# The second layer of a two-layer language-model tower rebuilt: slots of two heads on array tiles, rotation by swap copies, the product that keeps the top 16 on VectorE

## The chip, the cores and the metric

One core of a Trainium2 chip runs one program that computes the whole tower. The metric is the device time in microseconds of that core, from the first to the last instruction with what lies around it; lower is better. Everything is float32.

## The reference

Token ids (16 sequences of 512) are looked up in a table of width 128. Layer 0 adds a four-thread GRU with windowed attention and then a product-key expert layer; neither is touched. Layer 1, which the change rebuilds, is cut here to what it computes:

```python
# branch a: attention, 8 heads of 64, rotary embedding on q and k
xn = layernorm(h);  xn = xn / norm(xn) * sqrt(128) * gamma
q, k, v = split(xn @ w_qkv)                       # each 512 wide
q, k = rope(q), rope(k)                           # x*cos + rot(x)*sin
h = h + softmax(q @ k.T / 8) @ v @ w_out
# branch f: top-16 attention, 8 heads of 16
x = layernorm(h);  x = x + depthwise_conv3(x) + pos_b
q, k, v = split(x @ qkv_w.T + qkv_b)              # each 128 wide
# per head and query: the 16 largest logits of 512, softmax over these, times v
h = h + concat_heads(out) @ wo_w.T + wo_b
```

## The kernel before

`layer0` ends with all rows of the hidden state in memory. `layer1` then treats the 16 sequences one after the other. A sequence has 32 units (`UNITS`): 4 chunks of 128 queries by 8 heads. `walk` writes out, for each engine, the order of its tasks for each of the 32 steps of a sequence; a task of branch f runs `UNITS + F_LAG` = 42 units behind branch a, so while sequence s is in branch a, its predecessor is in branch f. `rounds` runs the first two sequences and the last ones written out, the rest in a loop of two.

A unit of branch a: `a_s` (TensorE, scores 128x512 into one of three rotating banks `SC`), `a_m` (VectorE, the row maximum), `a_e` (ScalarE, the exponential with its sum), `a_turn` (TensorE, four transposes into bank `AT`), `a_ev` (ScalarE, copy to `a_pt`), `a_v` (TensorE, four products with the values into `AO`). After 8 heads the chunk ends: `a_n` scales, `a_end1` transposes, `a_end2` multiplies with `w_out`, `a_h` adds the residual into `h1`.

A unit of branch f: `f_sc` (scores; `k_f` holds a copy of k per head with the other heads' rows zero, so all 128 rows are used), then on VectorE `f_max1`, `f_strike1`, `f_max2` and a second strike (8 largest values found and struck out, twice), `f_e_` (ScalarE, exponential), `f_mask` (VectorE, one operation that compares and multiplies, so that only struck places stay), `f_turn`, `f_ev`, `f_v` into `FO`, and the ends `f_n`, `f_end1`, `f_end2`, `f_h`.

Between the units stand "pieces". For branch a, one sequence ahead: two normalisations (`norm_a1` to `norm_a4`, `squares_a`, `scale_a1` to `scale_a3`), `turn_a`, 16 projections `project(j, w)` (q, q with swapped pairs, k, k with swapped pairs, for 4 head pairs), each multiplied on VectorE by its cosine or sine table (`rotate`) and added up on GpSimd (`rope_adds`), and 4 projections of v. For branch f: `norm_f1`, `norm_f2`, `turn_f`, `convolve`, `f_q`, `f_k` (eight ScalarE writes), `f_vals`. All the pieces share the one bank `R`. GpSimd also makes `h_f` (`residual_f`), once a sequence.

Each engine works in its written order, and waits on semaphores.

## Time and profile before

| | us |
|---|---|
| median of 3 runs (lowest, highest) | 8802.37 (8785.19, 8821.44) |
| span of the profiled execution | 8782.5 |
| TensorE busy in the span | 7318.8 (83%) |
| VectorE busy | 6654.6 (76%) |
| ScalarE busy | 3807.2 (43%) |
| GpSimd busy | 4344.1 (49%) |

The profile is of one execution; its own time beside the span isn't given, and the span lies just under the lowest of the three times. Busy shares are means over the whole program, whose first 5516 us belong to layer 0 and are bound otherwise; layer 1 has to be read from its own stretch. PE is TensorE's matmul part and PEld its weight load, DVE is VectorE, ACT ScalarE, POOL GpSimd, SP SyncE; DVEq and the like are an engine's sequencer.

### The profile page before, as it was taken

To read this page: it belongs to the slowest core of one execution; us is meant where nothing else is said; L and a number is where in the kernel's file an instruction comes from. 1 tells how busy PE (TensorE), PEld (TensorE's weight loads), DVE (VectorE), ACT (ScalarE), POOL (GpSimd) and SP (SyncE) were. 2 spreads that over 40 slices of the span, in tenths; PEclk is the share of its full clock that TensorE was granted. 3 is DMA by queue.
4 is the path that set the end of the run, shared out by engine and by line. 5 is a ranking of instruction groups with operands and counts; after the bars stand their busy time and mean duration, and the time that the engine had idled before them with its cause. 6 is when DMAs were issued, how large, how long until landed. Compare 5 with 4: busy or idle time off the path is not lost. (4 is left out here: it accounts for less than half of the span.)

```text
span 8782.5 us, 150117 instructions
## 1 busy us (share of the span) xinstructions
PE 7318.8 (83%) x43392; PEld 6312.4 (72%) x43392; DVE 6654.6 (76%) x30393; ACT 3807.2 (43%) x11122; POOL 4344.1 (49%) x4445
## 2 busy tenths in 40 slices
PE   7888888788878878878778784689999999889997
PEld 7787787777777777777777774366666666666675
DVE  5777777777777777777777775377788878878888
ACT  3444444444444444444444442244444444444443
POOL 2777777777777777777777777200000000000000
PEclk7676776777777777777777776799999999999998
DMA  2333333333333333333333333000000000000000
GB/s 63 103 103 104 103 104 104 101 104 102 103 103 103 104 102 103 104 102 103 104 103 104 103 102 103 26 3 3 5 3 4 3 4 5 3 4 4 5 2 3
DMA packets 240514, 574.51 MB, mean 65 GB/s; under 512 B 71216, under 2 KB 106032, under 8 KB 239536
## 3 DMA queue, kind: packets, MB, share of 16 engines
q0 software_dynamic: 198656, 541.33, 21.4%
q1 hardware_dynamic: 41136, 25.90, 1.0%
q14 instruction: 555, 4.55, 0.2%
q8 instruction: 167, 2.74, 0.1%
HBM read 558.56 MB, written 8.39 MB: 65 GB/s over the span
## 5 line engine op out<-in xcount | busy, mean ns | idle before, releaser
L392 POOL DMA_INDIRECT rows<-experts_dram,idx_of x4096 | 3988.9, 974 | 1269.9 <-issue 1249.4
L546 PE MATMUL S<-rows,weights_diag_of 128*128 128x128 f32 x6144 | 1014.6, 342 | 322.6 <-ACT weights_diag_of L706 316.0
L942 DVE CUSTOM_DVE_ANT_0 rows<-rows,q_tok_of 128x128 f32<-128x128 f32 x4096 | 969.0, 286 | 364.3 <-DMA rows<-experts_dram,idx_of 363.9
L546 PEld LDWEIGHTS S<-rows,weights_diag_of 128*128 128x128 f32 x6144 | 986.0, 256 | 349.4 <-ACT weights_diag_of L706 315.7
L442 PEld LDWEIGHTS nr_bank<-h_t_of,w_hh 128*128 128x128 f32 x8192 | 1069.4, 209 | 217.9 <-DVE h_t_of L839 176.1
L442 PE MATMUL nr_bank<-h_t_of,w_hh 128*128 128x16 f32 x8192 | 1063.4, 272 | 149.1 <-DVE h_t_of L839 148.3
L706 ACT ACTIVATE weights_diag_of<-ident,val 128x128 f32<-128x128 f32 x3072 | 918.1, 389 | 30.3 <-DVE val L957 30.3
L1531 ACT ACTIVATE a_p<-SC,a_nmax 128x512 f32<-128x512 f32 x512 | 352.9, 689 | 1326.7 <-DVE a_nmax L1661 1326.7
L1318 POOL TENSOR_TENSOR q_t_seq<-q_t_seq,turned 128x512 f32<-128x512 f32 x64 | 80.9, 1264 | 1513.4 <-DVE turned L1631 1383.4
L1667 DVE MAX8 top_a<-SC 128x8 f32<-128x512 f32 x512 | 357.4, 698 | 470.9 <-PE SC L1453 454.7
L1407 PEld LDWEIGHTS AO<-v_a_seq,a_pt 128*128 128x128 f32 x4096 | 563.7, 203 | 198.3 <-issue 185.7
L442 PE MATMUL z_bank<-h_t_of,w_hh 128*128 128x16 f32 x4096 | 614.0, 284 | 0.0
L1464 PE MATMUL FO<-v_f_seq,f_pt 128*128 128x17 f32 x4096 | 568.4, 272 | 14.6 <-ACT f_pt L1553 14.6
L442 PEld LDWEIGHTS z_bank<-h_t_of,w_hh 128*128 128x128 f32 x4096 | 579.9, 218 | 0.0
L1464 PEld LDWEIGHTS FO<-v_f_seq,f_pt 128*128 128x128 f32 x4096 | 550.5, 208 | 39.6 <-ACT f_pt L1553 33.6
L1398 PE MATMUL SC<-k_t_seq,q_t_seq 128*128 128x512 f32 x1024 | 561.1, 632 | 11.8 <-issue 10.1
L637 ACT ACTIVATE tr<-r_in 128x64 f32<-128x64 f32 x512 | 131.8, 257 | 974.9 <-DVE r_in L820 974.9
L1407 PE MATMUL AO<-v_a_seq,a_pt 128*128 128x64 f32 x4096 | 547.9, 280 | 2.0 <-ACT a_pt L1537 2.0
L1453 PE MATMUL SC<-k_f_seq,q_f_seq 128*128 128x512 f32 x1024 | 547.3, 617 | 0.0
L1323 POOL TENSOR_TENSOR k_t_seq<-turned 64x512 f32<-64x512 f32 x128 | 161.4, 1261 | 579.2 <-DVE turned L1631 570.1
L1537 ACT COPY a_pt<-AT 128x512 f32<-128x512 f32 x512 | 300.4, 587 | 230.8 <-PE AT L1421 230.7
L1547 ACT ACTIVATE f_e<-SC,f_nmax 128x512 f32<-128x512 f32 x512 | 354.6, 693 | 100.6 <-DVEq L1678 98.5
(219 smaller groups left out, 14901.7 us busy)
## 6 DMA issues: line engine op xcount, KB each, us to landing
rows<-experts_dram,idx_of POOLq DMA_INDIRECT x4096
pe_rows<-pe_dram SPq DMA_DIRECT2D x64, 64.0 KB, 1.9
hidden<-h_of SPq DMA_DIRECT2D x64, 64.0 KB
h_a_seq<-hidden SPq DMA_DIRECT2D x16, 256.0 KB, 2.8
out<-f_out SPq DMA_DIRECT2D x16, 256.0 KB, 2.3
w_qkv<-qkv_dram SPq DMA_DIRECT2D x1, 1280.0 KB, 5.4
emb<-tok_w_dram,tile_ids POOLq DMA_INDIRECT x64, 2.5
rope<-rope_dram SPq DMA_DIRECT2D x1, 1024.0 KB, 7.9
```

The lines of the kernel that those rows point to most:

```text
L392: pool.indirect_dma_start(out=rows[:, j, :], out_offset=None, in_=d["experts"], in_offset=bass.IndirectOffsetOnAxis(ap=idx[par][:, j:j + 1 ...
L442: m = pe.matmul(out[:, k * B:(k + 1) * B], w_hh[:, c:c + P], prev[:, k, :], start=(k == 0 and g != 0), stop=True, skip_group_check=True)
L546: m = pe.matmul(S[0][:, 0:P], weights_diag[g % 2][:, j, :], rows[:, g * GS + j, P:2 * P], start=(g == 0 and j == 0), stop=(g == UP_GROUPS ...
L706: nc.scalar.activation(weights_diag[g % 2][:, j % GS, :], ident[:, :], ACT.Copy, scale=val[:, j:j + 1]).then_inc(diag_ready, 1)
L942: own.mark(V.tensor_tensor_reduce(row, row, q_tok[par][:, :], 1.0, 0.0, ALU.mult, ALU.add, xd[:, g * GS + j:g * GS + j + 1]))
L1398: pe.matmul(score_bank(u, "a")[:, :], q_t[par][:, h // 2, c * P:(c + 1) * P], k_t[par][:, h, :], start=True, stop=True).then_inc(a_scores, 1)
L1407: m = pe.matmul(AO[:, h * DH:(h + 1) * DH], a_pt[:, u % 2, j, :], v_a[par][:, j, h * DH:(h + 1) * DH], start=(h == 0 and j == 0), stop=(j ...
L1453: pe.matmul(score_bank(t, "f")[:, :], q_f[par][:, c * P:(c + 1) * P], k_f[par][:, h, :], start=True, stop=True).then_inc(f_scores, 1)
L1464: m = pe.matmul(FO[:, h * (HD + 1):(h + 1) * (HD + 1)], f_pt[:, u % 2, j, :], v_f[par][:, j, h, :], start=(h == 0 and j == 0), stop=(j == ...
L1531: nc.scalar.activation(a_p[:, u % 2, :], score_bank(u, "a")[:, :], ACT.Exp, bias=a_nmax[:, u % 2:u % 2 + 1], accum_out=a_sum[:, u:u + 1]). ...
L1547: nc.scalar.activation(f_e[:, u % 2, :], score_bank((u + F_LAG) % UNITS, "f")[:, :], ACT.Exp, bias=f_nmax[:, u % 2:u % 2 + 1]).then_inc(f_ ...
L1667: own.mark(V.max(top_a[:, u % 2, :], score_bank((u + F_LAG) % UNITS, "f")[:, :]))
```

## The change

The unit becomes a slot of two heads (16 slots a sequence, `SLOTS1`), and branch f runs 30 slots (`F_SLOTS`) behind.

- Scores: the two heads of a pair lie on rows 0 to 63 and 64 to 127 of `q_t`, `k_t`, and each product uses only its half of the rows. Branch f's q and k are projected with 16 zero columns behind each head's 16, so that a head has 32 rows of its own, and a product uses one of four row groups.
- Values of branch a: the values are the stationary operand now, `AO` holds the transposed output of a head pair, each head in one half of its partitions. No transposing of the output is needed; the inverse sums are spread by a product (`spread_inv`) instead, and `a_scale` multiplies.
- Rotation: q and k are projected once each. ScalarE copies the result to `raw`, SyncE copies even and odd partitions crosswise into `swapped` by two transfers, and GpSimd makes two products and a sum. VectorE has no part in it.
- Both branches' transposes go through one bank `TB`. `SA` and `SF` are two banks each, `R` serves 26 named uses a sequence (`R_USES`).
- VectorE: `keep_top` is a plain product of the struck scores (struck places hold -2^64) and the exponentials. The two normalisations of branch a become one, with scale factors computed side by side. The convolution has one pass fewer, small steps are spread over three points of a slot.
- The first q, k, v projections cover one head pair instead of all four.

```diff
+SLOTS1 = CH * H // 2
+F_SLOTS = 30
+STRUCK = -(2.0 ** 64)
...
-            def a_s(s, u, par):
...
-                pe.matmul(score_bank(u, "a")[:, :], q_t[par][:, h // 2, c * P:(c + 1) * P], k_t[par][:, h, :],
-                          start=True, stop=True).then_inc(a_scores, 1)
+            def a_s(s, par, i, n):
+                j, c = divmod(i, CH)
+                if c == 0:
+                    pe.wait_ge(q_rotated, 4 * s + j + 1)
+                    pe.wait_ge(k_rotated, 4 * s + j + 1)
+                for e in range(2):
+                    half = slice(e * DH, (e + 1) * DH)
+                    wait(pe, a_exp, 2 * n + e - 1)
+                    pe.matmul(SA[:, e * T:(e + 1) * T], q_t[j % 2][half, c * P:(c + 1) * P], k_t[j % 2][half, :],
+                              start=True, stop=True).then_inc(a_scores, 1)
...
+            def f_sc(s, par, i, n):
...
+                for e in range(2):
+                    g = 2 * (p % 2) + e
+                    rows = slice(g * 32, (g + 1) * 32)
+                    wait(pe, f_exp, 2 * n + e - 1)
+                    pe.matmul(SF[:, e * T:(e + 1) * T], q_f[rows, p // 2, c * P:(c + 1) * P], k_f[rows, p // 2, :],
+                              start=True, stop=True, tile_position=(g * 32, 0)).then_inc(f_scores, 1)
...
+                for k in range(CH):
+                    for e in range(2):
+                        half = slice(e * DH, (e + 1) * DH)
+                        m = pe.matmul(AO[half, c * P:(c + 1) * P], v_a[j % 2][:, k, half], a_pt[:, i % 2, e, k, :],
+                                      start=(c == 0 and k == 0), stop=(k == CH - 1), skip_group_check=True)
...
+            def spread_inv(b, s, j):
+                fill(b, f"spread{j}")
+                pe.wait_ge(a_inv_ready, 4 * s + j + 1)
+                for c in range(CH):
+                    for e in range(2):
+                        m = pe.matmul(R[e * DH:(e + 1) * DH, c * P:(c + 1) * P],
+                                      a_inv[:, 2 * c + e:2 * c + e + 1].to_broadcast([P, DH]), ident[:, :],
+                                      start=(c == 0), stop=True, skip_group_check=True)
...
+            def rotate(w, b, s, j, moved, done):
+                side, dst = (0, q_t[j % 2]) if w == "q" else (1, k_t[j % 2])
+                pool.wait_ge(r_emptied, r_use(b, f"{w}{j}"))
+                wait(pool, a_scores, 2 * CH * (4 * s + j - 1))
+                own.mark(pool.tensor_tensor(dst[:, :], raw[side][:, :], rope[:, 2 * side, :], ALU.mult))
+                pool.wait_ge(moved, 32 * (4 * s + j + 1))
+                own.mark(pool.tensor_tensor(swapped[side][:, :], swapped[side][:, :], rope[:, 2 * side + 1, :], ALU.mult))
+                own.wait()
+                pool.tensor_tensor(dst[:, :], dst[:, :], swapped[side][:, :], ALU.add).then_inc(done, 1)
...
+                for e in range(2):
+                    sync.dma_start(dst[e:P:2, :], src[1 - e:P:2, :]).then_inc(filled_by, 16)
...
-                V.scalar_tensor_tensor(f_p[:, pq, :], f_s[:, pq, :], 0.1 * NEG, f_e[:, pq, :], ALU.is_le, ALU.mult
+                V.tensor_tensor(f_p[:, i % 2, e, :], f_s[:, i % 2, e, :], f_e[:, i % 2, e, :], ALU.mult
```

TensorE's and VectorE's orders within a slot (R uses are named by `first_use` and `second_use`; `ends` and `piece` hold the ends, normalisations and the convolution):

```python
# TensorE: a_s, turn_a head 0, f_sc, turn_a head 1, first_use, a_v,
#          turn_f head 0, f_v head 0, turn_f head 1, f_v head 1, second_use
# VectorE: a_m x2, ends, f_max1 x2, keep_top x2, piece, f_negate, f_strike1 x2,
#          piece, f_max2 x2, piece, f_strike2 x2
# ScalarE: keep_a 0, exp_a 0, keep_a 1, exp_a 1, first_use,
#          keep_f 0, exp_f 0, keep_f 1, exp_f 1, second_use
```

## Rows read from the trace of the kernel before

**Rows 1.** Windows by stage: busy us (instructions) of each engine, granted clock, DMA share, GB/s

```profile
0.00:5400.00 5400.00, 4355.24 (x26993) 4140.49 (x26994) 4074.65 (x23726) 2303.47 (x7994) 3988.10 (x4150) 0.73 0.35 102
...
5516.00:5602.00 86.00, 42.52 (x44) 10.77 (x44) 20.68 (x62) 5.74 (x14) 23.52 (x17) 0.50 0.13 43
5602.00:5709.00 107.00, 102.59 (x569) 69.58 (x570) 46.99 (x105) 52.70 (x123) 15.18 (x12) 0.98 0.00 1
...
6081.00:8437.00 2356.00, 2163.10 (x12160) 1603.80 (x12159) 1888.25 (x4757) 1107.51 (x2288) 199.91 (x156) 0.93 0.01 4
...
8607.00:8782.50 175.50, 131.88 (x601) 93.38 (x599) 143.44 (x355) 55.57 (x95) 1.05 (x1) 0.77 0.01 4
```

**Rows 2.** Timeline of GpSimd, the addition made once a sequence: start, duration

```profile
6280.11 1.60 POOL L1309 TENSOR_TENSOR h_f_seq<-h_mid,f_bo 128x512 f32<-128x512 f32 x1 [44.83 <-DVE h_mid L1704]
...
8436.36 1.60 POOL L1309 TENSOR_TENSOR h_f_seq<-h_mid,f_bo 128x512 f32<-128x512 f32 x1 [36.82 <-issue]
```

**Rows 3.** Timeline of TensorE over one unit without pieces

```profile
7051.59 1.02 PE L1398 MATMUL SC<-k_t_seq,q_t_seq 128*128 128x512 f32 x2
7052.45 1.02 PE L1453 MATMUL SC<-k_f_seq,q_f_seq 128*128 128x512 f32 x2
7053.31 1.00 PE L1407 MATMUL AO<-v_a_seq,a_pt 128*128 128x64 f32 x8
7054.15 1.02 PE L1464 MATMUL FO<-v_f_seq,f_pt 128*128 128x17 f32 x8
7055.01 0.63 PE L1421 MATMUL AT<-ident,a_p 128*128 128x128 f32 x4
7055.48 0.60 PE L1421 MATMUL FT<-ident,f_p 128*128 128x128 f32 x4
7055.92 1.02 PE L1398 MATMUL SC<-k_t_seq,q_t_seq 128*128 128x512 f32 x2
```

**Rows 4.** Timeline of VectorE: a's maximum and its follower; then one f unit

```profile
7111.36 0.67 DVE L1661 TENSOR_REDUCE a_nmax<-SC 128x1 f32<-128x512 f32 x1
7111.95 0.08 DVE L1672 MATCH_VALUE_LOAD f_s<-top_a,SC 128x8 f32 x1
...
8667.33 0.69 DVE L1667 MAX8 top_a<-SC 128x8 f32<-128x512 f32 x1
...
8668.73 0.14 DVE L1674 TENSOR_SCALAR f_nmax<-top_a 128x1 f32<-128x1 f32 x1
8668.79 0.68 DVE L1689 SCALAR_TENSOR_TENSOR f_p<-f_s,f_e 128x512 f32<-128x512 f32 x1
8669.39 0.68 DVE L1679 MAX8 top_b<-f_s 128x8 f32<-128x512 f32 x1
8670.10 0.09 DVE L1680 MATCH_VALUE_LOAD f_s<-top_b,f_s 128x8 f32 x1
...
8670.78 0.69 DVE L1667 MAX8 top_a<-SC 128x8 f32<-128x512 f32 x1
```

**Rows 5.** Waits in 6280 to 8436 us: total, times, longest

```profile
DVE top_a L1667 <- PE SC L1453: 326.8, 251, 4.2
...
PE R L1386 <- ACT k_f_seq L1525: 54.1, 11, 4.9
PE R L1372 <- DVEq L1642: 42.2, 11, 3.8
```

**Rows 6.** Groups by line and shape: count, busy us, mean ns, idle before

```profile
L1537 ACT COPY a_pt<-AT 128x512 f32<-128x512 f32 x481 | 282.3, 587 | 215.5 <-PE AT L1421 215.4
...
L1318 POOL TENSOR_TENSOR q_t_seq<-q_t_seq,turned 128x512 f32<-128x512 f32 x56 | 70.8, 1264 | 1420.0 <-DVE turned L1631 1290.1 <-issue 129.9
```

**Rows 7.** DMA issues: count, size, median us to landing

```profile
h_a_seq<-hidden SPq DMA_DIRECT2D x16, 256.0 KB, 2.8
```

**Rows 8.** Line of the f product: duration in ns, least, median and most

```profile
L1689 DVE SCALAR_TENSOR_TENSOR f_p<-f_s,f_e x352: 677/681/998, 6279.9 to 8430.3; 128x512 f32<-128x512 f32 x176
```

**Rows 9.** Timeline of the start: a projection, and the first score

```profile
5562.34 2.08 PE L1354 MATMUL R<-xn_t,w_qkv 128*128 128x512 f32 x2 [0.78 <-DVE turned L1631]
...
5602.13 3.65 PE L1398 MATMUL SC<-k_t_seq,q_t_seq 128*128 128x512 f32 x4 [0.67 <-ACT v_a_seq L1510]
```

More of the change, by code:

```diff
@@ L1126, in layer1 @@
         u_t = sb("u_t", [P, T + 2])
[L1127 removed]
         x_f = sb("x_f", [P, T])
[L1129 to L1130 removed]
+        q_f = sb("q_f", [P, 2, T])
+        k_f = sb("k_f", [P, 2, T])
         v_f = pair("v_f", [P, CH, H, HD + 1])
@@ new lines, in residual_f, with one @@
+            def residual_f(b, par):
+                pool.wait_ge(r_emptied, r_use(b, "a_out"))
+                if r_exists(b, "f_out"):
+                    pool.wait_ge(r_emptied, r_use(b, "f_out"))
+                pool.tensor_tensor(h_f[1 - par][:, :, :], h1[:, :, :], f_bo[:, :].unsqueeze(1).to_broadcast([P, CH, P]),
+                                   ALU.add).then_inc(hf_ready, 1)
+            def one(b, par, t):
+                if t == 0:
+                    own.wait()
+                    own.restart()
+                s, j = next_heads(b, par, t)
+                if t % CH == 1 and there(s):
+                    rotate("q", b, s, j, q_swapped, q_rotated)
+                if t % CH == 2 and there(s):
+                    rotate("k", b, s, j, k_swapped, k_rotated)
+                if t == 7 and there(b - 1):
+                    residual_f(b, par)
@@ new lines, in out_a @@
+            def out_a(b, s, cs):
+                if cs[0] == 0:
+                    fill(b, "a_out")
+                    pe.wait_ge(a_norm, 4 * s + 4)
+                for c in cs:
+                    for j in range(4):
+                        m = pe.matmul(R[:, c * P:(c + 1) * P], a_ot[:, j, c * P:(c + 1) * P], w_out[:, j, :],
+                                      start=(c == 0 and j == 0), stop=(j == 3), skip_group_check=True)
+                if cs[-1] == CH - 1:
+                    m.then_inc(r_filled, 1)
@@ L1561, in _, with empty, keep_raw @@
-            pre_a = [(8, 1, squares_a), (11, 1, turn_a)] + [(28 + c, 1, project_v(c)) for c in range(CH)]
-            pre_f = [(5, -1, turn_f), (7, -1, f_q), (8, -1, f_k)]
+            def empty(b, name, dst, **how):
+                act.wait_ge(r_filled, r_use(b, name))
+                if how:
+                    nc.scalar.activation(dst, R[:, :], ACT.Identity, **how).then_inc(r_emptied, 1)
+                else:
+                    nc.scalar.copy(dst, R[:, :]).then_inc(r_emptied, 1)
+            def keep_raw(b, w, s, j, done):
+                wait(act, done, 4 * s + j)
+                empty(b, f"{w}{j}", raw["qk".index(w)][:, :])
@@ new lines, in f_h, with moments @@
+            def f_h(b, s, par):
+                dve.wait_ge(r_filled, r_use(b, "f_out"))
+                dve.wait_ge(hf_ready, s + 1)
+                wait(dve, out_stored, 16 * s)
+                V.tensor_tensor(f_out[:, :, :], R[:, :].rearrange("p (c n) -> p c n", c=CH), h_f[par][:, :, :], ALU.add
+                                ).then_inc(r_emptied, 1)
+            def moments(level, src, stats, mv):
+                if level == 0:
+                    for c in range(CH):
+                        own.mark(V.bn_stats(stats[:, c, :], src[:, c, :]))
+                else:
+                    own.wait()
+                    for c in range(CH):
+                        own.mark(V.bn_aggr(mv[:, c, :], stats[:, c, :]))
@@ L1733, in _ @@
             own.wait()
             dve.sem_inc(weights_ready, 1)
-            dve.wait_ge(cleared, 5)
-            for _, _, f in pre_a:
-                f(0, 0)
-            own.wait()
-            rounds(dve, lambda b, par: walk(b, par, tasks, pre_a + pre_f, own))
+            dve.wait_ge(cleared, 3)
+            rounds(dve, one)
 def build(nc, d, out):
```

891 lines of the change are left out of this document (460 added, 431 removed), and 3 rows, old and new, of the table R_USES.

## The prediction

> **What bounds the kernel now.** I read the windows by stage first [rows 1]. The diff leaves the first layer alone, and that stretch (to about 5516 us) is carried over unchanged. The second layer takes the last 3266 us: 86 us of start at a granted clock of 0.50, 107 us in which only the attention branch (a) runs, a long stretch in which both branches run, and 175 us in which only the top-16 branch (f) is left. In the long stretch TensorE is busy 2163 of 2356 us (92%) at a clock of 0.93, VectorE 1888 (80%), ScalarE 1108 (47%), GpSimd 200 (8%). The period of one sequence comes from one GpSimd instruction that every sequence has once: 11 periods lie between the two rows shown, so (8436.36 - 6280.11) / 11 = 196.0 us [rows 2].
>
> Then the timeline of TensorE for one step without extra work [rows 3]: start to start 0.86 (a scores), 0.86 (f scores), 0.84 (a values), 0.86 (f values), 0.47 and 0.44 (transposes): 4.33 us for a unit of one head and 128 queries in both branches. VectorE's timeline [rows 4] gives 3.45 us for the five f operations of a unit (8667.33 to 8670.78) and 0.59 for a's maximum. So a unit costs 4.3 on TensorE, 4.0 on VectorE: the two are close, and VectorE waits for f's scores 327 us in 2156 (about 30 a sequence) [rows 5]. TensorE in turn stood for about 12 us a sequence while the next f operands were prepared; two of its lines are (54.1 + 42.2) / 11 = 8.8 us of that [rows 5]. A shorter TensorE alone can therefore give only what lies between 196 and VectorE's own work.
>
> **The change, part by part**, per sequence of 16 slots (one slot is two heads, 128 queries, both branches).
>
> VectorE: it is busy 1888/2356 x 196 = 157 us a sequence now. Removed: 16 rope products at 0.60 (a 512-wide two-input operation, start to start, as f_p in rows 4) = 9.6; the second normalisation with its scaling, about 3.3 (14 small operations at about 0.2; an estimate from the 0.14 of a small one plus its wait); one convolution pass 0.6; 16 negations at 0.06 = 1.0. The product that keeps the top 16 takes the place of a scalar-tensor-tensor of the same size and inputs: no gain. Result 142 us, 8.9 a slot. Alternating two heads also hides dependent gaps (the second maximum starts its follower 0.71 later, f_p 0.60 later, rows 4); per pair 2 x (3.45 + 0.59) - 4 x 0.11 - 0.06 = 7.6 us, to which 16 slots add about 20 us of normalisations, ends and the convolution: 141 again.
>
> TensorE without any sharing of the array: a slot is 2 x 4.33 = 8.66, so 138.6. Beside it 8 q and k projections (6.9; 16 before), v as 16 narrow products (3.4), the spread of the inverse sums 32 x 0.21 (6.8, new; it replaces the four-fold turning of a's output), a's output product 16 x 0.21 (3.4), f's padded q and k 4 x 0.86 (3.4; 1.7 before), f's values and output 1.7, three turnings 1.4: 27. Sum 166, as much as now by the same count. The whole gain on TensorE hangs on whether two products on different rows or columns of the array run side by side. No row of this trace shows one. Bounds: a pair costs 0.86 (all shared) or 1.72 (nothing shared). Each float32 product shows as two records one after the other (x2 in rows 3), so I take the middle: the second record of one lies beside the first of the next, a pair of scores costs 1.29, the 8 value products 9 records of 0.105 = 0.95 instead of 1.68, and a spread the same. That takes 13.8 + 11.7 + 3.0 off: 137 us. All shared: 121.
>
> Against it stand about six changes a slot between whole, row-split and column-split array. A record of scores lasts 1.02 us while the next starts after 0.86 [rows 3]; if each change lets the 0.16 of tail show, 6 x 0.16 x 16 = 15 us, if none 0. I take 15: 153 us. The Trainium skill (TensorEngine Tiling (Array Packing), Key Properties) says that changing the tiling mode drains TensorE; by that rule the 15 stand, without it the sum would be the 137 above. No run here shows it yet.
>
> GpSimd takes 6 operations per head pair of 128x512: 24 x 1.26 [rows 6] + 1.6 = 32 us in a period of 160, in-order, 7.6 us against a group of four slots (40 us): covered. If that cover went, k would be late for a group's first scores. The swap copies are 16 SBUF to SBUF transfers; the nearest row is a 256 KB load that lands in 2.8 us [rows 7], they are half as large, and they have about two slots (20 us); hidden at 2.8, at ten times that not. Beside GpSimd a two-input product on VectorE took up to 998 ns instead of 681 [rows 8]: 32 of 160 us x 32 products x 0.3 us = 2 us at most a sequence; in the reserve. ScalarE: copies of 0.59 [rows 6]; it is busy 47% of 196 = 92 us now [rows 1], loses k_f's eight writes and gains about as many copies; 92 of 160, not a bound.
>
> Queues. f's score buffer is one pair of banks: the scores of slot n+1 wait on TensorE for the exponentials of slot n, behind which its transposes, values and projections are queued. In VectorE's order two a maxima, two first maxima, two products, the negation and two strikes end at 1.2 + 1.2 + 1.2 + 0.2 + 1.4 = 5.2 us, and two exponentials of about 0.7 (ScalarE's copy of that size takes 0.59, rows 6) end about 6.6 us into a slot of 7.6; the scores (1.3) end near 8.0 and are wanted at 8.9 (after two a maxima): 1 us of slack. The two engines therefore can't average over slots: each slot costs nearly the longer one. Slots 4 to 9 carry VectorE's normalisations and convolution (about 10 to 11.5 us), slot 3 TensorE's output product (10.5 to 11.5), the rest 8.4 to 9.8. Adding the larger figure slot by slot gives 150 without the drains and 159 with them. I take **160 us a sequence, 10.0 a slot**.
>
> Fill and drain. Start: now 20 projections pass one bank at half clock, each 2.08 us [rows 9] plus hand-over, and the first score is at 5602 [rows 9]. After, the first slot needs q, k and v of one head pair, one swap (2.8) and six GpSimd operations, without the second normalisation: about 5553, 49 us sooner. A-only: 32 units take 107 us now [rows 1], 6.7 for two. After, TensorE does 1.29 + 0.94 + 0.95 + about 1 of the rest = 4.2, plus a stall of about 0.8 since both transposes share one bank that ScalarE must empty, plus ends: 5.3 a slot, between 4.2 and 6.7. There are 30 such slots: 160 us. Both: 226 slots x 10.0 = 2260. F-only: 34 slots; VectorE needs 2 x 3.45 - 0.5 = 6.4, and the clock there is 0.77 now [rows 1], so 7.2: 245; last output 8. Sum: 5553 + 160 + 2260 + 245 + 8 = **8226 us** of span, against 8782.5 now. The median of the runs lies 20 us above that span (8802.4), so 8246; I say 8240.
>
> **Rivals.**
> (a) No sharing at all; the change does not do what its name says. TensorE has 166 + 15 = 181 a sequence, with waits 185; 226 slots x 11.56 = 2613, a-only 190: 8610 span, about 8625. For it: no row shows two products side by side. Still faster than now, since the present stalls (196 against 166 of work) go. Chance 0.24.
> (b) All shared, and VectorE alone sets the pace: 148 a sequence, 170 us less than forecast over 14.1 periods: about 8070. The Trainium skill (TensorE: Matmul & The Clock Gate, Part 3) reports 3.07 times the rate for four row tiles, with starts 4 ns apart. By that rule a pair costs one product, TensorE has 121 (137 with drains), and this rival is the result; no run here shows it yet. Chance 0.16.
> (c) The other side, slower: the granted clock. Now it is 0.93 over the long stretch, but 0.73 over the first layer where TensorE is busy 81% of the time [rows 1]. After, TensorE waits at up to several handoffs a slot and uses half the array in part of its work. If the clock stays at 1.2 GHz for half of the time (granted about 0.73 to 0.75), 153 becomes about 207 us, and 226 slots x 12.9 gives 8226 + 14.1 x 47 = 8890. It decides from a period of 200 us, a granted clock of 0.77. Against it: branch a alone ran at 0.98 with TensorE 96% busy [rows 1], and the pieces that make it stand now are spread over the slots. Chance 0.08.
> The forecast (sharing in part, 152 to 175 a sequence) has 0.50; 0.02 is left for anything near no change.
>
> **How the numbers follow.** Each microsecond of period is worth 226/16 = 14.1 us. 8240 with its own range 8130 to 8460 (periods 152 to 175). For 8 in 10: from (b)'s 8070 to past (a)'s 8625, taking 8060 to 8660. A measurement of this kernel tells about 0.5% (44 us) from no change: faster by more than that in (forecast), (a), (b) = 0.90, within 0.02, slower 0.08.
>
> **What would show it.** The period between two h_f additions on GpSimd: 160; 185 is (a), 148 (b), over 200 (c). A pair of a scores start to start on TensorE: 0.43 to 0.86 between the two means sharing. VectorE busy share in the long stretch near 0.88, with the product f_p at 0.60 to 0.69. The granted clock of that stretch at or above 0.9. First a score near 5553. Idle before f's first maximum for f's scores below 10 us a sequence. The prediction is wrong if the two engines wait for each other in every slot (the 1 us of slack not holding), if swap copies land late, or if the clock falls.

## The result: 8204 us, 6.8% faster, and the profile after

The changed kernel takes **8203.97 us** (median of 4 runs, 8193.02 to 8206.73) against 8801.91 us (median of 4 runs) before. The ratio is 0.9324, with a 95% interval of 0.9303 to 0.9346. The forecast was 8240, from 8060 to 8660. The profiled execution has a span of 8204.9 us.

Windows by stage of the kernel after: busy us (instructions) of TensorE, its weight load, VectorE, ScalarE and GpSimd, then the granted clock, the DMA share and GB/s. They answer to [rows 1].

```profile
5560.50:5720.00 159.50, 136.81 (x1055) 82.68 (x1056) 69.09 (x154) 92.91 (x213) 59.60 (x47) 0.99 0.08 30
5720.00:7951.00 2231.00, 2083.99 (x15095) 1439.89 (x15092) 2086.21 (x4816) 1262.99 (x2574) 451.62 (x346) 0.94 0.05 17
7951.00:8205.00 254.00, 246.25 (x1056) 190.95 (x1055) 211.54 (x510) 80.97 (x138) 1.27 (x1) 0.56 0.01 4
6111.00:7869.00 1758.00, 1639.00 (x11837) 1132.80 (x11838) 1634.67 (x3786) 989.24 (x2015) 357.86 (x276) 0.93 0.05 18
```

The first three lines are the stages of layer 1: only branch a, both, only branch f. The fourth is eleven periods of the long stretch. VectorE's share rose from 80% to 93% and TensorE's from 92% to 93%: on average neither has much air. The slots themselves, further below, show which of the two sets the pace where.

The timeline of GpSimd gives the period, as in [rows 2]; only the first and the last of 12 additions are shown.

```profile
6111.32 1.27 POOL L1309 TENSOR_TENSOR h_f_seq<-h_mid,f_bo 128x512 f32<-128x512 f32 x1 [5.87 <-DVE f_out L1703]
...
7868.89 1.26 POOL L1309 TENSOR_TENSOR h_f_seq<-h_mid,f_bo 128x512 f32<-128x512 f32 x1 [5.87 <-DVE f_out L1703]
```

(7868.89 - 6111.32) / 11 = **159.8 us a sequence**, against 196.0 before and 160 in the forecast.

Next the timeline of TensorE for one whole slot, with two uses of `R` in it (start, duration, what, count of records). It answers to [rows 3].

```profile
6699.63 1.13 PE L1402 MATMUL SA<-k_t,q_t 64*128 64x512 f32 x4
6700.69 0.66 PE L1425 MATMUL TB<-ident,a_p 128*128 128x128 f32 x4
6701.27 1.13 PE L1415 MATMUL SF<-k_f,q_f 32*128 32x512 f32 x4
6702.33 0.66 PE L1425 MATMUL TB<-ident,a_p 128*128 128x128 f32 x4
6702.83 1.02 PE L1336 MATMUL R<-xn_t,w_qkv 128*128 128x512 f32 x2
6703.78 1.09 PE L1447 MATMUL AO<-a_pt,v_a 128*64 128x128 f32 x16
6704.81 0.66 PE L1435 MATMUL TB<-ident,f_p 128*128 128x128 f32 x4
6705.30 0.96 PE L1460 MATMUL FO<-v_f_seq,f_pt 128*128 128x17 f32 x8
6706.23 0.63 PE L1435 MATMUL TB<-ident,f_p 128*128 128x128 f32 x4
6706.69 0.96 PE L1460 MATMUL FO<-v_f_seq,f_pt 128*128 128x17 f32 x8
6707.50 1.10 PE L1378 MATMUL R<-x_f,f_wqk 128*128 128x512 f32 x2
```

From start to start, a pair of a scores takes 1.06 us (6699.63 to 6700.69), a pair of f scores 1.06, the values of two a heads 1.03, and the slot without its two uses of `R` 6.92. Two scores one after the other took 1.72 [rows 3]. So the second of a pair costs next to nothing beyond the 0.86 of the first, and 0.20 shows on top. The turning takes 0.58 between two split products, 0.50 or 0.49 with a split product only ahead of it, and 0.46 after an unsplit one (0.47 and 0.44 in [rows 3]).

VectorE and GpSimd at the same place, from their timelines (the number in brackets is idle time before, and what ended it):

```profile
6703.72 1.27 DVE L1684 TENSOR_TENSOR f_p<-f_s,f_e 128x512 f32<-128x512 f32 x2
6704.91 1.23 DVE L1665 TENSOR_SCALAR f_nmax<-top_a 128x2 f32<-128x2 f32 x1
6706.18 0.09 DVE L1669 MATCH_VALUE_LOAD f_s<-top_a,SF 128x8 f32 x1
```

```profile
6704.85 1.27 POOL L1298 TENSOR_TENSOR k_t<-raw_k,rope 128x512 f32<-128x512 f32 x1 [4.31 <-ACT raw_k L1542]
```

An operation on two numbers per partition lasts 1.23 us: it ends at 6706.14, and GpSimd's product beside it at 6706.12. The durations of the two lines over the eleven periods (count: least, median and most in ns) show that this is not rare; `f_p` had a most of 998 before [rows 8].

```profile
L1684 DVE TENSOR_TENSOR f_p<-f_s,f_e x352: 668/679/1764, 6112.3 to 7858.1; 128x512 f32<-128x512 f32 x176
...
L1665 DVE TENSOR_SCALAR f_nmax<-top_a x176: 155/168/1237, 6114.3 to 7860.1; 128x2 f32<-128x2 f32 x176
```

And groups by line and shape in the same stretch (count, then busy us and the mean in ns):

```profile
L1665 DVE TENSOR_SCALAR f_nmax<-top_a 128x2 f32<-128x2 f32 x176 | 60.7, 345 | 9.3 <-DVE rs_a L1718 2.4
...
L1778 DVE TENSOR_SCALAR x_f<-u_t,conv_w,conv_b 128x512 f32<-128x512 f32 x11 | 16.4, 1492 | 0.0
```

The mean of the negation is twice its median: the difference is waiting. Which of the two engines starts first decides it. Of the 176 negations 40 start while a GpSimd operation is running, and all 40 end 22 to 28 ns after that operation; in 22 cases GpSimd's operation starts during the negation, and these take 157 to 169 ns. The products `f_p` behave alike: all 33 that start during a GpSimd operation end 0.55 us after it, and none of the 84 beside which GpSimd starts later is delayed. In the kernel before, 22 negations of one value per partition started during a GpSimd operation, and none took more than 148 ns, while the 22 products that did so were delayed. So the negation waits in the form that the change gave it, two heads in one operation; no run splits it again.

The convolution's first pass, a tensor-scalar over 512 values, takes 1492 ns each time, since it always falls beside a GpSimd operation. It takes 540 in gpsimd_light below, with less work on GpSimd, and 543 in second_keep_on_gpsimd, with more work there but never at that moment.

What engines waited for in the same stretch (total, times, longest), to set beside [rows 5]:

```profile
DVE a_nmax L1638 <- PE SA L1402: 74.2, 42, 3.6
...
PE R L1342 <- DVE f_out L1703: 49.0, 12, 4.1
...
PE TB L1435 <- ACT a_pt L1586: 29.5, 19, 3.3
...
DVE top_a L1660 <- PE SF L1415: 19.2, 28, 1.7
```

VectorE's wait for f's scores fell from 326.8 us to 19.2, 1.7 a sequence. What is left is a wait for a's scores, 6.7 a sequence, and once a sequence TensorE stands 4 us until `f_out` has freed bank `R`.

The means hide that the slots differ. These are slots 5, 6 and 9 of one sequence (the first is slot 0), cut where TensorE starts a's scores, in the columns of the windows above:

```profile
6249.75:6258.69 8.94, 8.94 (x68) 6.17 (x66) 8.68 (x19) 4.32 (x10) 3.09 (x4) 1.00 0.12 42
6258.69:6273.84 15.15, 10.59 (x65) 8.01 (x64) 14.53 (x37) 6.73 (x14) 3.40 (x3) 0.77 0.10 29
6291.05:6306.50 15.45, 11.00 (x62) 6.70 (x61) 14.98 (x36) 6.85 (x15) 5.18 (x5) 0.87 0.05 19
```

In slot 5 TensorE is busy all the time at its full clock: it sets the length. In slots 6 and 9 VectorE does. Over eleven sequences of the trace these two take 15.4 and 15.3 us on average, VectorE is busy 14.7 and 14.8 us in them, TensorE is idle 4.5 and 3.5 us (of 10.8 us in the whole sequence), and its granted clock is 0.80. In eleven of the sixteen slots TensorE is idle for less than 0.2 us. So most slots are bound by TensorE, and VectorE's time counts mainly in a few.

### The profile page after: what moved, and what is told of

It is laid out like the page before. It is cut to its first block and busy times, and to the rows that moved or that the text cites. A ratio compares the mean times of both kernels' runs of the same rounds, so it can differ in the third digit from the quotient of the medians.

```text
span 8204.9 us, 151588 instructions
## 1 busy us (share of the span) xinstructions
PE 6876.5 (84%) x44352; PEld 5906.4 (72%) x44352; DVE 6496.2 (79%) x29529; ACT 3768.3 (46%) x10994; POOL 4604.5 (56%) x4635
## 5 line engine op out<-in xcount | busy, mean ns | idle before, releaser
L1298 POOL TENSOR_TENSOR q_t<-raw_q,rope 128x512 f32<-128x512 f32 x64 | 85.8, 1341 | 1321.2 <-ACT raw_q L1542 1321.2
L1425 PEld LDWEIGHTS TB<-ident,a_p 128*128 128x128 f32 x2048 | 223.2, 145 | 443.7 <-issue 371.1
L1606 ACT ACTIVATE f_e<-SF,f_nmax 128x512 f32<-128x512 f32 x512 | 355.6, 695 | 286.2 <-DVE f_s L1669 286.2
L1638 DVE TENSOR_REDUCE a_nmax<-SA 128x1 f32<-128x512 f32 x512 | 327.9, 681 | 189.7 <-PE SA L1402 189.3
L1586 ACT COPY a_pt<-TB 128x512 f32<-128x512 f32 x512 | 299.6, 585 | 362.5 <-PE TB L1425 358.9
L1600 ACT ACTIVATE a_p<-SA,a_nmax 128x512 f32<-128x512 f32 x512 | 355.0, 693 | 200.1 <-DVE a_nmax L1638 186.8
L1592 ACT COPY f_pt<-TB 128x512 f32<-128x512 f32 x512 | 299.2, 584 | 276.6 <-PE TB L1435 275.1
L1435 PE MATMUL TB<-ident,f_p 128*128 128x128 f32 x2048 | 365.0, 306 | 41.0 <-ACT a_pt L1586 35.6
L1425 PE MATMUL TB<-ident,a_p 128*128 128x128 f32 x2048 | 348.7, 295 | 46.0 <-ACT f_pt L1592 23.7
L1660 DVE MAX8 top_a<-SF 128x8 f32<-128x512 f32 x512 | 329.5, 685 | 42.6 <-PE SF L1415 42.0
```

Of the source, the lines that this page charges most:

```text
L1425: m = pe.transpose(TB[:, c * P:(c + 1) * P], a_p[:, e, c * P:(c + 1) * P], ident[:, :])
L1435: m = pe.transpose(TB[:, c * P:(c + 1) * P], f_p[:, i % 2, e, c * P:(c + 1) * P], ident[:, :])
L1600: nc.scalar.activation(a_p[:, e, :], SA[:, e * T:(e + 1) * T], ACT.Exp, bias=a_nmax[:, e:e + 1], accum_out=a_sum[:, j % 2, 2 * c + e:2 * c ...
L1606: nc.scalar.activation(f_e[:, i % 2, e, :], SF[:, e * T:(e + 1) * T], ACT.Exp, bias=f_nmax[:, e:e + 1]).then_inc(f_exp, 1)
L1638: V.tensor_reduce(a_nmax[:, e:e + 1], SA[:, e * T:(e + 1) * T], AX, ALU.max, negate=True).then_inc(a_max, 1)
L1660: own.mark(V.max(top_a[:, e, :], SF[:, e * T:(e + 1) * T]))
```

## The experiments

Twelve kernels were timed, each against the kernel before on the same chip. Ratios compare best across chips; the last columns are worked out from eleven periods of each trace (period, and the busy time of TensorE and VectorE, all per sequence), with the granted clock. The kernel before took 8784.6 to 8792.0 us (medians) beside the experiments and 8801.9 beside the changed kernel, so a gain read from the medians is 10 to 17 us larger than one read from the ratios. The last columns are of one execution each.

| kernel | median us | ratio to before (95%) | period | TensorE | VectorE | clock |
|---|---|---|---|---|---|---|
| before | 8801.91 | 1 | 196.0 | 180.0 | 157.8 | 0.93 |
| after | 8203.97 | 0.9324 (0.9303 to 0.9346) | 159.8 | 149.0 | 148.6 | 0.93 |
| same_rows | 8582.33 | 0.9763 (0.9747 to 0.9780) | 183.1 | 179.4 | 150.6 | 0.92 |
| head_by_head | 8260.69 | 0.9397 (0.9381 to 0.9413) | 163.2 | 154.3 | 149.3 | 0.96 |
| turn_first | 8254.92 | 0.9399 (0.9384 to 0.9415) | 165.4 | 153.4 | 150.3 | 0.90 |
| f_h_early | 8217.66 | 0.9354 (0.9328 to 0.9379) | 161.1 | 152.6 | 149.2 | 0.91 |
| mask_as_before | 8205.13 | 0.9339 (0.9316 to 0.9363) | 159.5 | 148.4 | 148.6 | 0.94 |
| warm_tail | 8199.10 | 0.9332 (0.9311 to 0.9352) | 158.9 | 147.4 | 148.5 | 0.95 |
| negate_by_reduce | 8178.98 | 0.9305 (0.9289 to 0.9320) | 158.6 | 148.0 | 146.4 | 0.94 |
| gpsimd_light | 8162.90 | 0.9294 (0.9278 to 0.9309) | 156.3 | 148.8 | 142.4 | 0.93 |
| second_keep_on_gpsimd | 8124.42 | 0.9244 (0.9227 to 0.9261) | 155.4 | 145.7 | 142.4 | 0.96 |
| no_second_strike | 8119.97 | 0.9235 (0.9210 to 0.9259) | 154.5 | 148.0 | 128.9 | 0.94 |
| neg_keep_gpsimd | 8107.69 | 0.9226 (0.9198 to 0.9254) | 154.5 | 147.0 | 139.3 | 0.94 |
| both_keeps_on_gpsimd | 8041.86 | 0.9151 (0.9128 to 0.9173) | 148.7 | 144.1 | 126.3 | 0.96 |

TensorE's column has to be read with the clock. Busy time multiplied by the granted clock estimates its work at the full clock: 167 us a sequence in the kernel before, 139 in the changed kernel, 165 in same_rows, 148 in head_by_head, and 138 to 140 in all the others. Among those, a busy time between 144.1 and 153.4 is therefore nearly all a matter of the clock (0.96 to 0.90) and not of the work. No run shows why one variant gets a higher clock than another.

### Do products on different rows run side by side?

**same_rows** puts both heads' scores on the same rows of the array.

```diff
-                    half = slice(e * DH, (e + 1) * DH)
+                    half = slice(0, DH)
...
-                    g = 2 * (p % 2) + e
+                    g = 2 * (p % 2)
```

> Both heads of a pair of score products use the same rows of the array (the first head's data twice; so the second head's scores are the first's again), in both branches. Everything else stands. Theory A (rows shared in full): the pair goes from 1.06 us start to start to about 1.9, TensorE gets 32 x 0.86 = 27 us more a sequence and becomes the bound: period from 160 to about 178, time about +260 us. Rival P (shared in part, as forecast): pair +0.43, 13.8 us a sequence, and the period rises by under 14, to 165 to 172. Rival V (VectorE alone sets the pace and TensorE has slack of over 25 us a sequence): no change within 0.5%.

TensorE's timeline of this kernel, the pair of a scores and what follows:

```profile
6705.50 1.98 PE L1402 MATMUL SA<-k_t,q_t 64*128 64x512 f32 x4
6707.41 0.66 PE L1425 MATMUL TB<-ident,a_p 128*128 128x128 f32 x4
```

The pair takes 1.91 us from start to start instead of 1.06, twice 0.86 and the same 0.19 on top. The program is 378 us longer, and the period goes from 159.8 to 183.1, more than the 260 us and the 178 that were expected. Same shapes, same count, same order: the sharing of the array by the scores alone is worth 23 us a sequence here, and it is sharing in full. Of the extra array time (32 pairs at 0.85, 27 us a sequence) the most reaches the end, so TensorE has little air in the changed kernel; its idle time falls from 10.8 to 3.7 us a sequence.

**head_by_head** keeps the column halves of a's values and of the spread sums, but issues one head's products, then the other's.

```diff
-                for k in range(CH):
-                    for e in range(2):
+                for e in range(2):
+                    for k in range(CH):
```

> The same products of a's values and of the spread sums, but all four of one head, then all four of the other, so that neighbours in the queue mostly use the same columns. Theory A (neighbours on different columns run side by side): the 16 records of a's values take about 1.7 us plus hand-over instead of 1.03, 0.7 x 16 + 0.75 x 4 = 14 us more TensorE a sequence, period up by 5 to 12 us, time +70 to +170. Rival (order within the group does not matter): spacing and time as they were.

TensorE's timeline, a's values and what follows:

```profile
6706.38 1.58 PE L1447 MATMUL AO<-a_pt,v_a 128*64 128x128 f32 x16
6707.89 0.33 PE L1435 MATMUL TB<-ident,f_p 128*128 128x128 f32 x1
```

The 16 records take 1.51 us instead of 1.03, and the program 57 us more: under the 70 that was the least expected. Two column tiles overlap fully when their products alternate; head by head they take longer, though not the 1.7 that products one behind the other would take. The loss would be larger at an equal clock: TensorE's work at the full clock grew by 9 us a sequence, its busy time only by 5.3, since this execution had a clock of 0.96.

### What makes VectorE's small operations long?

**gpsimd_light** takes GpSimd's two products of the rotation out and leaves its sum.

```diff
-                own.mark(pool.tensor_tensor(dst[:, :], raw[side][:, :], rope[:, 2 * side, :], ALU.mult))
...
-                own.mark(pool.tensor_tensor(swapped[side][:, :], swapped[side][:, :], rope[:, 2 * side + 1, :], ALU.mult))
-                own.wait()
-                pool.tensor_tensor(dst[:, :], dst[:, :], swapped[side][:, :], ALU.add).then_inc(done, 1)
+                pool.tensor_tensor(dst[:, :], raw[side][:, :], swapped[side][:, :], ALU.add).then_inc(done, 1)
```

> GpSimd leaves out both products of the rotation and makes only the sum, so it works a third as long (about 11 us a sequence instead of 31); q and k are not rotated. Theory L (VectorE's operations of two inputs and of the fast form wait for GpSimd): f_p's mean falls from 0.75 to about 0.70, the small operations to about 0.2, VectorE loses 5 to 6 us a sequence and the time falls by 50 to 90 us. Rival C (GpSimd costs nothing that counts, the small operations are slow for another reason): time within 20 us of the changed kernel.

VectorE's work is untouched, yet its busy time falls from 148.6 to 142.4 us a sequence, just the forecast's sum of 142; the mean of `f_p` goes from 750 to 685 ns, that of `f_nmax` from 345 to 166, and the convolution's first pass from 1493 to 540 (medians). The period falls by 3.5 us, the median by 41 (26 by the ratios, whose intervals overlap). That is less than the 50 to 90 expected: VectorE's waits went as the theory said, but not all of the time saved lies in slots that VectorE sets.

**negate_by_reduce** lets GpSimd be and writes the negated maximum as a reduction over the eight sorted values, instead of as a tensor-scalar.

```diff
-                own.mark(V.tensor_scalar(f_nmax[:, :], top_a[:, :, 0], -1.0, None, ALU.mult))
+                own.mark(V.tensor_reduce(f_nmax[:, :], top_a[:, :, :], AX, ALU.max, negate=True))
```

> The negated maximum comes from a reduction over the 8 found values instead of a multiplication by -1. In the profile after, the multiplication took 0.16 us without and up to 1.23 with GpSimd at work, 0.33 in the mean. Theory L (an operation of one input in the fast form, or of two inputs, waits for GpSimd's operation; a reduction does not): mean near 0.17, 2.6 us less a sequence on VectorE, time 20 to 45 us less. Rival (any small operation at this place is slow): mean stays near 0.33, no change.

The line of the negation in this kernel (least, median, most in ns):

```profile
L1665 DVE TENSOR_REDUCE f_nmax<-top_a x176: 158/164/171, 6096.7 to 7829.9; 128x2 f32<-128x16 f32 x176
```

It reads eight times as much and never waits: the longest of 176 is 171 ns, where the tensor-scalar reached 1237, though again 40 of them start while a GpSimd operation is running. The median is 25 us lower, with every run below every run of the changed kernel, but only 17 by the ratios, whose intervals overlap; the period is 1.2 shorter. A gain of this size is likely and not settled. The Trainium skill (Advanced Engine Details and Errata, GPSIMD Details) says that GpSimd shares a read and a write interface with VectorE, and that they conflict in a two-port mode or with two inputs from SBUF. The product with two such inputs (up to 1764 ns) agrees with it, and so does the reduction with one; that the small tensor-scalar runs in a two-port mode is what the rule would need, and no run here shows the mode.

**mask_as_before** writes the product as the former scalar-tensor-tensor.

```diff
-                V.tensor_tensor(f_p[:, i % 2, e, :], f_s[:, i % 2, e, :], f_e[:, i % 2, e, :], ALU.mult
+                V.scalar_tensor_tensor(f_p[:, i % 2, e, :], f_s[:, i % 2, e, :], 0.1 * STRUCK, f_e[:, i % 2, e, :], ALU.is_le, ALU.mult
```

> The kept product is made by the old operation (compare and multiply) in the new place. Theory: the operation has the same size and inputs and costs the same, so the time stays within 0.3% of the changed kernel. Rival: the plain product is cheaper or dearer beside GpSimd, which would show as a mean other than 0.75 us.

Its mean is 750 ns, as that of the plain product, and the time is the same. This part of the change bought nothing by itself.

### Which waits cost the period?

**f_h_early** moves the operation that frees bank `R` (`f_out`) ahead on VectorE, to shorten TensorE's wait of 4 us.

```diff
-                if t == 6 and there(b - 3):
-                    f_h(b, b - 3, 1 - par)
...
                 piece(b, par, t, 2)
+                if t == 5 and there(b - 3):
+                    f_h(b, b - 3, 1 - par)
```

> The output addition f_h moves from the start of VectorE's slot 6 to the end of slot 5. Theory: TensorE's wait for it before v's projection (4.5 us a sequence) goes, and with it most of VectorE's wait for a's scores in the slots behind (6.7 us a sequence): 2 to 5 us a sequence, 30 to 70 us in all. Rival: the work of f's output is late itself, VectorE then waits at the new place, no gain or a small loss (up to 30 us).

Waits of this kernel over eleven periods:

```profile
PE TB L1435 <- ACT a_pt L1586: 32.4, 13, 3.7
DVE top_a L1660 <- PE SF L1415: 32.2, 37, 1.8
PE AO L1447 <- issue: 23.4, 22, 2.0
PE R L1342 <- DVE f_out L1703: 12.7, 12, 1.1
```

The wait aimed at fell from 49.0 to 12.7 us, and nothing was won: 161.1 a sequence, if anything longer. Waits for f's scores (19.2 to 32.2) and ahead of `AO` (9.7 to 23.4) took back part, so that TensorE's idle time fell only from 10.8 to 8.5 us a sequence. Its busy time rose from 149.0 to 152.6 for the same work, at a clock of 0.91 instead of 0.93. The slots show where: slot 6 is 0.9 us shorter, and slot 7, right behind it, goes from 8.2 to 11.2 us with its clock down from 0.92 to 0.67 (means over eleven sequences). VectorE did not wait at the new place, which the rival had expected. So here a wait could not simply be subtracted from the period; whether the edit itself lowered the clock is not shown.

**turn_first** puts the turning of a's first head ahead of the next a scores on TensorE.

```diff
-                if a := pair_at(b, par, t, 0):
-                    a_s(*a)
                 turned = pair_at(b, par, t, 1)
...
+                if a := pair_at(b, par, t, 0):
+                    a_s(*a)
```

> TensorE turns a's first head before the scores instead of between a's and f's scores, so the two kinds of scores follow each other: one change of array form less in a slot. Theory D (each change costs about 0.2 us): 0.2 to 0.3 us less a slot on TensorE, 3 to 5 us a sequence, of which a third to all shows since the two engines alternate as the bound: -15 to -60 us. Rival W (the turning now waits for the last copy of f's transposes at the head of the slot and holds a's scores up): TensorE's waits for that copy and VectorE's for a's scores grow, time the same or up to 60 us more.

```profile
DVE a_nmax L1638 <- PE SA L1402: 125.8, 77, 4.4
PE TB L1425 <- ACT f_pt L1592: 55.6, 60, 2.5
```

These are its waits over eleven periods. The turning must wait until ScalarE has emptied the one bank `TB`, and the scores now wait behind it: 55.6 us instead of 19.5 for the bank, 125.8 instead of 74.2 on VectorE for a's scores. The program is 51 us longer. Not all of that is these waits: TensorE's idle time grew by only 1.2 us a sequence (10.8 to 12.0), the other 4.4 of the 5.6 us of period are its busy time at a clock of 0.90 instead of 0.93. Whether the new waits lowered the clock is not shown.

Theory D had almost nothing to save, as TensorE's timeline shows:

```profile
6699.50 1.13 PE L1402 MATMUL SA<-k_t,q_t 64*128 64x512 f32 x4
6700.56 1.13 PE L1415 MATMUL SF<-k_f,q_f 32*128 32x512 f32 x4
6701.62 0.66 PE L1425 MATMUL TB<-ident,a_p 128*128 128x128 f32 x4
```

A pair on 64 rows each takes 1.06 us also when a pair on 32 rows each follows at once. Going from one split to another costs what going back to the whole array costs, so no change of form was saved; TensorE's work at the full clock fell by about 1 us a sequence instead of 3 to 5.

**no_second_strike** takes the two largest operations at the end of VectorE's slot out.

```diff
-                V.match_replace(f_s[:, i % 2, e, :], top_b[:, e, :], f_s[:, i % 2, e, :], STRUCK).then_inc(f_struck, 1)
+                dve.sem_inc(f_struck, 1)
```

> VectorE leaves out the second strike (only the 8 largest are kept), 0.67 us for each head: 1.3 a slot, 21 a sequence. Everything else stands. Rival V (VectorE alone sets the pace): the period falls by all of it, 160 to 139. Theory B (both engines are near the bound, slot by slot): TensorE with 134 us of work, a clock below full and its waits holds the period at 148 to 153, time -100 to -170 us, and VectorE's wait for a's scores grows from 6.7 to over 15 us a sequence.

Its window over eleven periods, and its largest wait on VectorE in them:

```profile
6086.48:7786.42 1699.94, 1627.64 (x11837) 1127.92 (x11837) 1417.95 (x3081) 989.47 (x2015) 363.00 (x276) 0.94 0.05 18
```

```profile
DVE a_nmax L1638 <- PE SA L1402: 206.7, 108, 5.0
```

VectorE has 19.7 us less to do a sequence, and the period falls by 5.3. The rest is given back at once as waiting for a's scores, 18.8 a sequence instead of 6.7, while TensorE is busy 148.0 of 154.5. So VectorE alone does not set the pace: TensorE stands right behind it. The 1.2 us saved in each slot count only where VectorE sets the length: 3.1 of the 5.3 us are in slots 6 to 9. The program is 84 us faster by the medians and the period is 154.5, both a little short of the least that was expected (100 us, 153).

### Moving the product to GpSimd

**second_keep_on_gpsimd** gives the second head's product to GpSimd; **neg_keep_gpsimd** adds the negation by reduction; **both_keeps_on_gpsimd** moves both heads' products and has the negation by reduction too. The core of the last:

```diff
+            def keep_second(i, n):
+                for e in range(2):
+                    pool.wait_ge(f_struck, 2 * n + e + 1)
+                    pool.wait_ge(f_exp, 2 * n + e + 1)
+                    wait(pool, f_turned, 2 * n + e - 3)
+                    pool.tensor_tensor(f_p[:, i % 2, e, :], f_s[:, i % 2, e, :], f_e[:, i % 2, e, :], ALU.mult
+                                       ).then_inc((f_probs, f_probs1)[e], 1)
...
-                if p := pair_at(b, par, t, F_SLOTS + 1):
-                    keep_top(p[2], p[3], 0)
```

> The product that keeps the top 16 is made on GpSimd for the second head of each pair, on VectorE for the first. VectorE has 0.60 us less a slot, 9.6 a sequence; GpSimd 1.3 us more a slot, 20 a sequence, and works 31% of the time instead of 20%. Theory V (VectorE's time sets most slots): 3 to 8 us a sequence less after what the additional waiting for GpSimd takes back (about 2 us), time -40 to -110. Rival G (waits for GpSimd eat it, the more so as f_p and the small operations meet it more often): no change or up to +60.

> The reduction for the negated maximum and the second head's kept product on GpSimd, together. Theory: with more work on GpSimd the saved wait of the negation is worth more than alone (0.37 to 0.17 us a slot, 3 us a sequence), so both gains add: 25 to 50 us less than with the product on GpSimd alone, about 8090. Rival: TensorE has become the bound and the second gain is lost, within 15 us of it.

> As the run before it, with both heads' kept products on GpSimd. VectorE loses another 0.6 to 1.0 us a slot (f_p took 1.04 in the mean beside the busier GpSimd), GpSimd is at work 45% of the time. Theory: TensorE holds the period, a gain of 0 to 3 us a sequence against the run before it, time within -40 to 0. Rival: in-order waits of GpSimd (the products stand behind the rotation's waits for the swap copies) make the products late, TensorE waits for them, slower than the run before it by up to 100.

With one product moved the median falls by 80 us, and the period by 4.4. Of these 4.4 us 3.3 are TensorE's shorter busy time at a clock of 0.96 instead of 0.93, and 1.1 are idle time saved. The other product, still on VectorE, pays for the company:

```profile
L1696 DVE TENSOR_TENSOR f_p<-f_s,f_e x176: 670/841/1694, 6105.1 to 7800.3; 128x512 f32<-128x512 f32 x176
```

That is its line in second_keep_on_gpsimd: a median of 841 ns against 679, a mean of 1043. The negation by reduction on top gives 17 us more by the medians, less than the 25 expected and less than the intervals can tell. With both products moved, no large product with two inputs is left on VectorE to wait. The window of this kernel over eleven periods, and its waits of VectorE for a's scores:

```profile
6082.61:7718.13 1635.52, 1584.70 (x11836) 1093.58 (x11836) 1388.86 (x3433) 995.31 (x2015) 781.74 (x629) 0.96 0.06 19
```

```profile
DVE a_nmax L1650 <- PE SA L1414: 185.3, 114, 4.8
```

The median is 8041.86 us (8035.41 to 8043.10), 0.9151 of the kernel before: **1.9% below the changed kernel** (0.9151 / 0.9324), more than was expected of it. VectorE's busy share is down to 85%, TensorE's is 97%: this version is bound by TensorE.

It also pays more than no_second_strike, though it leaves VectorE about as much to do (126.3 and 128.9) and both have the same matmuls. The product stands early in VectorE's slot, between f's first maxima and the negation for which f's exponentials and then the next scores wait; the second strike stands at its end. The slots show where the difference of 5.9 us in the period lies: slots 6 to 9 together take 39.6 us here, 45.6 in no_second_strike and 48.7 in the changed kernel (means over eleven sequences). That the place of the product in VectorE's order makes this difference is argued and not shown. The granted clock (0.96 against 0.94) differs too: TensorE is busy 3.9 us less for the same work.

### The end, where the clock is low

**warm_tail** adds two full-array products to each slot in which only branch f runs.

```diff
+                if isinstance(b, int) and b * SLOTS1 + t in range(SLOTS1 * B + 2, SLOTS1 * B + F_SLOTS):
+                    for _ in range(2):
+                        pe.matmul(SA[:, 0:T], w_qkv[:, 0, 0:P], xn_t[:, :], start=True, stop=True)
```

> In the last 28 slots, where only branch f is left, TensorE makes two more 512-wide products a slot into a bank that nobody reads. The granted clock there was 0.56 and TensorE busy 97% of 254 us, while VectorE needs 6.4 us a slot (218 in all). Theory H (the low clock holds the tail up and more work raises it): clock there above 0.8, the tail 15 to 30 us shorter. Rival (the clock stays low): the work adds 28 x 1.7 = 48 us to the tail.

Windows of 50 us in that stretch, first after, then warm_tail:

```profile
8000.00:8050.00 50.00, 49.74 (x180) 35.90 (x176) 43.66 (x104) 16.00 (x27) 1.27 (x1) 0.50 0.02 6
```

```profile
8000.00:8050.00 50.00, 50.00 (x211) 29.86 (x210) 44.13 (x103) 15.79 (x27) 0.00 (x0) 0.81 0.00 1
```

The granted clock rose from 0.50 (the 1.2 GHz level) to 0.81, a mix of both levels. But TensorE was full before and after, and VectorE has 104 and 103 instructions in 50 us: the added products took just what the clock gave. The time is the same: from the last of a's scores to the end it is 261.7 us in the changed kernel and 266.5 in this one, neither the 15 to 30 us less of the theory nor the 48 more of the rival. What a high clock without added work would give here stays open.

## Why the prediction was right, by its own steps

**The start.** Forecast: the first score at 5553. It came at 5560.5, of which 10 us are layer 0, which ended that much later in this execution; from the first memset of layer 1 it was 31.9 us, against 34.5 forecast.

**Only a.** 160 us forecast, 160 measured (5560.5 to 5720.3). **Both.** 2260 forecast, 2231 measured: 9.87 us a slot instead of 10.0. **Only f and the end.** 253 forecast, 254 measured, but by another engine: the forecast had VectorE set 7.2 a slot at a clock of 0.77; TensorE was busy 97% of it at a clock of 0.56. The sum was right by luck there. In the stretch with only a, the stall of 0.8 us that it named for the shared bank `TB` is there, 0.77 us in most slots of TensorE's timeline. The terms add up: 8226 + 7.5 - 29 + 1 = 8205.5 against a span of 8204.9. The 20 us that the forecast added from span to median did not come back: the profiled execution was this time the longest of the four.

**TensorE: the term that was mis-sized.** The forecast took the middle, a pair at 1.29, half shared, and 153 us a sequence with 15 for changes between whole and split array. Sharing is full, as rival (b) had it: same_rows shows 0.85 saved of 0.86. A change of the array's split costs 0.1 to 0.2 us each (0.20 in a pair, 0.19 in a's values, about 0.1 in the turning after f's scores), some 0.8 a slot, 13 a sequence: near the 15. A slot without `R` is then 6.92, 16 of them 110.7, and the uses of `R` 28 more (start to start, where the clock was full), so about 139 at the full clock, as busy time times clock says too: 14 less than forecast. A clock of 0.93 turns this into the 149.0 of the trace. The forecast's own 153 came from rows at the full clock [rows 3] and left the clock of the long stretch out of the sum; with 0.93 in it, it would have been 164. The Trainium skill (TensorEngine Tiling (Array Packing), Key Properties) says that changing the tiling mode drains TensorE; the trace agrees, by the 0.20 that both a shared and an unshared pair show on top, and by the 1.06 between two different splits in turn_first.

**VectorE: a missing term.** The forecast's sum of 142 is what it has when GpSimd works a third as long (142.4 in gpsimd_light). Beside the rotation it is 148.6. The forecast gave this 2 us at most, from products of 512 only; it is 6.2, since small operations wait for a whole GpSimd operation too. Two of its signs failed with it: VectorE's share is 0.93 and not 0.88, and `f_p` takes 0.75 in the mean (0.68 in the median) and not 0.60 to 0.69.

**The queue.** The forecast held that the two engines cannot average over slots, and took the longer one slot by slot. That held in kind: 159.8 is 11 above either engine's busy time, slot 3 with the output product took 10.8 as forecast, and no_second_strike, with 19.7 us less on VectorE, came down by only 5.3. It did not hold slot by slot: of slots 4 to 9, forecast at 10 to 11.5 each, two took 15.4 and 15.3 and the other four 8.2 to 9.8. Together they are 66.7 us, inside the 60 to 69 of the forecast; that the sum came out is luck in part. The 1 us of slack for f's scores held as well (1.7 us of waits a sequence); what was late instead were a's scores, which stand behind a use of `R` and f's values on TensorE.

The errors have opposite signs (about 14 us less at the full clock, 10 of which the clock of 0.93 took back, and 6 more on VectorE), and the period hit 160 partly for that reason: the mechanism was right in its parts, the exact number is luck.

**Rival (a)**, no sharing, is excluded by the timeline; same_rows takes the sharing from the scores only and leaves it to a's values, so that its period of 183.1 near the 185 worked out is no test of that sum (165 at the full clock against the rival's 181). **Rival (b)** had the sharing right and the time wrong (148 a sequence): its TensorE figure of 137 is near the measured 139 but was for the full clock, VectorE's 142 lacked GpSimd's share, and its "alone" did not hold. **Rival (c)** did not come: the clock was 0.93 to 0.94 in the long stretch. Rotation by swap copies was hidden: 128 KB landed in 2.0 us (median), and GpSimd was busy 32.5 us a sequence against 32 forecast.

## What to carry to other kernels

Where two heads use half the rows each, let their products alternate on different rows or columns: the second was free here, and a change of the split cost 0.1 to 0.2 us, also from one split to another, so few changes a loop are wanted. Work moved to GpSimd is not free for VectorE; count the rest of a running GpSimd operation as delay for each two-input or tensor-scalar operation that starts beside it (the one over a single value per partition was spared), write small steps as reductions, and either move all the large products with two inputs or know what the rest will pay. When two engines are both busy over 90%, cut the trace into slots and look which engine is idle in each: here VectorE set a few of sixteen, and 19.7 us taken off it evenly gave back 5.3. Before two variants are compared, multiply TensorE's busy time by its granted clock: with the same work it was busy 144.1 to 153.4 us a sequence, a difference larger than most of the edits made.

## What the runs showed of the hardware that was not expected

- A VectorE tensor-scalar on 128x2 values, 0.155 us at its shortest, took up to 1.237 us beside a GpSimd product of 1.27 us: in all 40 cases in which GpSimd had started first, and in none of the 22 in which it had not. The reduction in its place never took more than 0.171, and a tensor-scalar on 128x1 in the kernel before never more than 0.148.
- A float32 pair of scores on 64 or on 32 rows each takes the time of one (0.86) and 0.20 more, whether the whole array or another split follows; on the same rows 1.91.
- Sixteen records on column halves take 1.03 us alternating and 1.51 head by head.
- The granted clock fell to 0.50 in a stretch where TensorE was busy 99% with narrow products and turnings, and was 0.81 when two full-array products a slot were added, with no change in time.
